# Giving up 31 of the 40 unread identity transposes of an eight-core attention kernel

**Profile.** How to read it: one execution, slowest core, us unless ns; L and a number is a source line. 1 busy time by engine, 2 the same in 40 slices (tenths; PEclk the granted TensorE clock), 3 DMA queues, 4 the chain that set the end, 5 groups by cost and what they waited for, 6 DMA issues and landing times.

```text
span 246.4 us, 4620 instructions; the slowest of 8 cores (244.5 to 246.4 us)
## 1 busy us (share of the span) xinstructions
PE 231.7 (94%) x1554; PEld 178.3 (72%) x1554; DVE 165.6 (67%) x273; ACT 86.1 (35%) x124; POOL 6.2 (3%) x11
## 2 busy tenths in 40 slices
PE   0799999999999999999999999999999999979991
PEld 0689899675799958999578754536546788767880
DVE  0696996529998687999989887867342111787762
ACT  2473531213544234444431134345346250024310
POOL 0004000000000000000000000020000000000000
PEclk9999999999999999999999999999999999999998
DMA  5899999499998169980498866999999220000112
GB/s 131 248 350 305 343 339 311 115 275 300 338 317 309 63 170 262 313 259 24 141 254 263 279 186 188 286 299 314 327 333 343 102 72 16 0 0 4 43 43 86
DMA packets 15638, 51.42 MB, mean 209 GB/s; under 512 B 2128, under 2 KB 2640, under 8 KB 15568
## 3 DMA queue, kind: packets, MB, share of 16 engines
q1 hardware_dynamic: 15472, 51.07, 66.0%
q10 hardware_dynamic: 144, 0.07, 0.2%
HBM read 50.08 MB, written 1.05 MB: 208 GB/s over the span
## 4 chain that ended last, share of the span: by engine, by line
PE 93%; DMA 3%; DVE 2%; issue 1%; DVEq 0%
PE bank L604 12%; PE bank L606 12%; PE bank L605 12%; PE bank L746 12%; PE bank L679 6%; PE score_banks L714 3%; PE score_banks L765 3%; PE bank L765 3%; PE score_banks L766 3%; PE score_banks L769 3%; PE bank L766 3%; PE bank L769 3%; DMA ident<-in_ident 3%; PE bank L847 2%; PE bank L838 2%; PE bank L732 2%
## 5 line engine op out<-in xcount | busy, mean ns | idle before, releaser
L604 PE MATMUL bank<-x_hi,w_hi 128*128 128x256 f32 x248 | 71.4, 288 | 0.0
L606 PE MATMUL bank<-x_hi,w_lo 128*128 128x256 f32 x248 | 70.1, 283 | 0.0
L605 PE MATMUL bank<-x_lo,w_hi 128*128 128x256 f32 x248 | 70.1, 283 | 0.0
L867 ACT CAST w_hi<-w_raw 128x1024 fp32r<-128x1024 f32 (+1 forms) x32 | 32.7, 1021 | 51.1 <-DMA w_raw<-in_weights 25.9
L604 PEld LDWEIGHTS bank<-x_hi,w_hi 128*128 128x128 f32 x248 | 47.5, 191 | 3.6 <-issue 3.6
L605 PEld LDWEIGHTS bank<-x_lo,w_hi 128*128 128x128 f32 x248 | 47.5, 192 | 0.0
L606 PEld LDWEIGHTS bank<-x_hi,w_lo 128*128 128x128 f32 x248 | 47.5, 191 | 0.0
L1015 DVE TENSOR_TENSOR w_lo<-w_raw,w_hi 128x1024 fp32r<-128x1024 f32 (+1 forms) x32 | 37.4, 1185 | 0.0
L1142 DVE TENSOR_TENSOR vw_lo<-bank,vw_hi 128x512 fp32r<-128x512 f32 x32 | 21.7, 688 | 21.3 <-ACT vw_hi L925 20.9
L746 PE MATMUL bank<-w_raw,values 128*64 128x512 f32 x128 | 30.6, 603 | 0.0
L925 ACT CAST vw_hi<-bank 128x512 fp32r<-128x512 f32 x32 | 18.6, 586 | 33.7 <-PE bank L746 22.7
(11 more groups left out here) (142 smaller groups left out, 286.9 us busy)
## 6 DMA issues: line engine op xcount, KB each, us to landing
w_raw<-in_weights SPq DMA_DIRECT2D x86, 512.0 KB, 7.9
rows<-in_x SPq DMA_DIRECT2D x2, 512.0 KB, 7.3
w_raw<-in_weights SPq DMA_DIRECT2D x4, 256.0 KB, 9.5
x<-in_x SPq DMA_DIRECT2D x2, 512.0 KB, 8.5
out_y<-w_raw SPq DMA_DIRECT2D x4, 256.0 KB, 2.0
w_raw<-in_bias SPq DMA_DIRECT2D x1, 512.0 KB, 3.4
rows<-in_scales SPq DMA_DIRECT2D x1, 384.0 KB, 10.1
context<-in_ctx_t SPq DMA_DIRECT2D x1, 256.0 KB, 9.2
```

The lines of the kernel that those rows point to most:

```text
L604: pe.matmul(acc, hi, rhs_hi, start=first, stop=False)
L605: pe.matmul(acc, hi, rhs_lo, start=False, stop=False)
L606: return pe.matmul(acc, lo, rhs_hi, start=False, stop=last)
L867: nc.scalar.copy(split_of(w_hi, step)[:, cols], raw_of(step)[:, cols]).then_inc(act_high, 1)
```

**Old kernel.**

| what | value |
|---|---|
| time, median of 3 runs | 249.15 us |
| profiled execution: its own time / span of its slowest core (core 3) | 247.92 / 246.4 us |
| TensorE matmuls (PE), busy | 231.7 us (94%) |
| VectorE (DVE), busy | 165.6 us (67%) |
| ScalarE (ACT), busy | 86.1 us (35%) |
| mean granted TensorE clock, over the cores | 0.996 to 1.000 |
| identity transposes never read, 40 at L847, median of one | 273 ns |
| transposes of x at L613 (9.9 to 13.1 us), one | 357 to 421 ns |
| transposes of the new x at L776 (213.2 to 219.7 us), one | 270 to 288 ns |
| waits of PE, all that the view lists: L847 for the identity; L800, L796, L813, L838 in the tail | 7.9; 0.6, 0.5, 0.4, 0.2 us |

**Reference program.**

```python
def reference(x, ctx, mask, g_xattn, g_ffn, wq, wk, wv, wo, weight, bias, gate_w, in_scale, out_scale):
    # attention: 32 heads of 128 for q, 8 for k and v, 64 context rows
    h = layernorm(x)
    q, k, v = h @ wq, ctx @ wk, ctx @ wv          # heads split, k and v repeated 4 times
    q, k = rope(q), rope(k)
    attn = softmax(q @ k.T / sqrt(128) + mask)
    x = x + tanh(g_xattn) * ((attn @ v) @ wo)
    # routed layer with the signs of the weight
    h = layernorm(x)
    routing = softmax(h @ gate_w.T)               # 8 experts
    y = (h * (routing @ in_scale)) @ sign(weight).T * (routing @ out_scale) + bias
    return x + tanh(g_ffn) * y
```

**Change tried.** The steps W2.3 and W3.5 behind the turning of x and W4.9 and W5.14 in the tail are taken off the list; W0.9 stays. The other steps keep their order. The lines of the list from the second on are only broken anew.

```diff
 ORDER_OF_WORK = """
-    W0.9 X0 X1 W2.3 W3.5 k0 H0.0 H0.1 H1.0 H1.1 H2.0 q0.0 J q0.1 q1.0 B k1 ...
+    W0.9 X0 X1 k0 H0.0 H0.1 H1.0 H1.1 H2.0 q0.0 J q0.1 q1.0 B k1 ...
...
-    PV0.14 PV1.11 s2 PV0.15 PV1.12 PV1.13 PV1.14 Y0 PV1.15 L0 s3 G0 W4.9 R0 Y1 I0 W5.14 L1 s4 O0 s5 s6 F0.0.0 G1 ...
+    PV0.14 PV1.11 s2 PV0.15 PV1.12 PV1.13 PV1.14 Y0 PV1.15 L0 s3 G0 R0 Y1 I0 L1 s4 O0 s5 s6 F0.0.0 G1 ...
```

More of the change, by code:

```diff
@@ L55 @@
 ORDER_OF_WORK = """
[L56 to L62, removed]
+    W0.9 X0 X1 k0 H0.0 H0.1 H1.0 H1.1 H2.0 q0.0 J q0.1 q1.0 B k1 q1.1 q2.0 q2.1 q3.0 q3.1 q4.0 q4.1 k2 k3 k4 k5 k6 k7 q5.0 KF q5.1 v0 v1 S0
+    v2 v3 S1 U0 q6.0 q6.1 q7.0 q7.1 T0 q8.0 q8.1 q9.0 U1 S2 v4 v5 v6 v7 q9.1 S3 VF T1 q10.0 U2 q10.1 q11.0 T2 q11.1 q12.0 U3 q12.1 q13.0 T3
+    S4 o0.0 o0.1 o1.0 q13.1 S5 o1.1 U4 q14.0 q14.1 o2.0 T4 q15.0 U5 o2.1 S6 q15.1 T5 o3.0 o3.1 o4.0 PV0.0 U6 PV0.1 PV0.2 o4.1 o5.0 o5.1 T6
+    o6.0 S7 o6.1 o7.0 U7 PV0.3 PV0.4 o7.1 o8.0 o8.1 T7 o9.0 o9.1 o10.0 PV1.0 PV1.1 PV1.2 o10.1 o11.0 o11.1 PV0.5 PV1.3 o12.0 o12.1 o13.0
+    PV1.4 PV1.5 o13.1 o14.0 o14.1 PV1.6 PV1.7 s0 PV1.8 o15.0 o15.1 PV1.9 PV1.10 PV0.6 PV0.7 PV0.8 PV0.9 PV0.10 PV0.11 PV0.12 s1 PV0.13
+    PV0.14 PV1.11 s2 PV0.15 PV1.12 PV1.13 PV1.14 Y0 PV1.15 L0 s3 G0 R0 Y1 I0 L1 s4 O0 s5 s6 F0.0.0 G1 F0.0.1 R1 F0.1.0 I1 s7 F0.1.1 O1
+    F1.0.0 F1.0.1 F1.1.0 F1.1.1
 """
```

**Predicted.** The prediction took TensorE, busy for 94% of the span, to bound the kernel. 0.5 us gained at the start and nothing in the tail gave 249.15 - 0.5 = 248.65, say 248.7 us, 8 times in 10 within 247.7 to 252.0.

**Outcome.** The edit cost 0.6% of the run time.

| | before | after |
|---|---|---|
| time, median of 10 runs each | 248.47 us (247.73 to 249.53) | 249.91 us (249.46 to 251.23) |
| ratio | | 1.006, 95% interval 1.0036 to 1.0084 |
| profiled execution: slowest core / all cores | 246.4 / 244.5 to 246.4 us | 249.7 / 244.7 to 249.7 us |
| mean granted TensorE clock of the cores | 0.996 to 1.000 | 0.967 to 0.987 |
| from the end of the last PV product to the start of the signed product, mean of 8 cores | 9.04 us | 9.30 us |

31 transposes fewer, and the kernel is 0.6% slower: 1.44 us by the medians. The instructions of VectorE, ScalarE, GpSimd and SyncE stand in the same order as before; only TensorE's list has changed. In three of the executions behind this text (268.8, 273.0 and 279.4 us) two to four cores of one die ran markedly longer at a lower clock, and the ratios and the mean spans of a core leave them out.

A forecast was written before the change was run, and what follows sets the result against it.

The forecast's parts named there:

- What bounds the tail: Tail: the 9 stand in a wait for the routing's exponential, the 14 before VectorE's low parts; nothing is gained.
- the clock would stay full: Tail: losing 2.9 us of TensorE work, likelier no clock fall, since no wait reaches about 4 us.
- that risk: Tail: clock falls to 1.2 GHz between 218 and 222 us, about 251.7 us; slower by over 1% given 0.30.
- The gain of 0.5 us at the start: Start: first context product begins 0.96 us earlier, the next, after the cast, at about 14.7 instead of 15.23.
- That TensorE carries the gain through the stream: Between start and tail: TensorE waits for nothing the profile lists, so the start's 0.5 us shows at the end.
- The smaller risk: Whole kernel: the orders of VectorE and ScalarE, worked out from all steps, change with the list; no size given.

**Why the prediction was wrong.**

**What bounds the tail: right at full clock.** The prediction said that the tail's 23 transposes lie in waits for ScalarE and VectorE, so that taking them away moves nothing. With a full clock that holds: on the one core of the kernel after whose clock fell only as the signed product began (start 223.9 us, fall 224.0), the way to it took the same 9.04 us as before.

**The step that failed: that the clock would stay full was taken as the likelier outcome.** This rested on the end of the kernel before, where TensorE idled altogether and its clock stayed full for about 4 us (3.2 to 5.2 over the cores). From this I argued that no wait in the tail gets that long, so that the clock would more likely stay full. In the kernel after it fell all the same, on all eight cores, with no single wait in the tail over 1.65 us. An entirely idle stretch told how late the fall comes after the last work, and nothing of how much thin work keeps it away. That no row showed a stretch this thin I had written myself, and it should have weighed more than the length of single waits.

**The main cause** is the tail's clock: without its 23 transposes the granted clock fell to 0.50, that is 1.2 GHz, for 3.4 to 10.2 us on each core, and the signed product ran at half speed at first. The tail, from the last PV product to the last signed product, took 25.74 us on average over the cores before and 27.13 after: 1.38 us more, against 1.44 measured in the medians (on the slowest core of the profiled execution it took 1.8 more). With the transposes of the start put back and those of the tail still out, the kernel took 250.10 us, 1.0062 of the kernel before, and the clock fell on all eight cores. With those of the tail put back and those of the start out, no core fell, the tail took 25.74 us and the kernel 249.14 us, 1.0025 with an interval that reaches 1.

**The size of that risk** was put at 1 us ahead of the signed product and 2 to 2.5 us in it, 251.7 us in all. Measured: 0.26 and 1.12 us on average, 0.3 and 1.5 on the slowest core. The slowed turning and first scales were hidden under VectorE's chain: its first low part for the signed product ended 8.8 us after the last PV product on every core, before and after. The 0.3 us came from the last steps ahead of the signed product, the second half of the logits and the output scales. They wait for VectorE too (until 7.6 us), and at 1.2 GHz, on seven of the eight cores, the scales ended at 9.54 us in place of 8.83. In the signed product the low clock was put at 4 to 5 us. On those seven cores it had fallen well before, and over all eight only 1.3 to 3.7 us of it, 2.55 on average, lay in that product. Half of 2.55 is close to the 1.12 measured.

**The gain of 0.5 us at the start** was over-sized. The context product did start earlier, 0.2 to 0.5 us behind the turning of x on average in place of 0.85. But the next product waits for the cast of the first half of the weights: behind the turning of x it began after 1.81 us at best with the transposes, and after 1.44 without. The prediction let it start 0.1 us after the cast had ended and so arrived at half a microsecond; it started 0.25 us after, on nearly every core without the transposes. At best 0.37 us is there, and where the attention ends 0.14 to 0.36 of it: from the turning of x to the last PV product the quickest core took 202.2 us in each of the four kernels with the start's transposes, 202.06 with those alone given up and 201.84 with all 31.

**That TensorE carries the gain through the stream** failed too. That it waits for nothing between start and tail was read from one core, and others of the same execution did wait there. Over all the kernels the slowest cores took 204.1 to 206.2 us with the transposes, 204.5 and 204.9 without. On the quickest TensorE idled for under 0.1 us in that stretch, on the slowest for 3.0, most of it waiting for weights to land or to be split. The metric reads the slowest core, and with the start's transposes given up alone it shows no gain: 1.0025, interval 0.9999 to 1.0051. The mean span of a core shows none either, 245.5 us with and without them.

**The smaller risk**, that VectorE's and ScalarE's orders change with the list, did not come true: they are the same.

**What to carry to other kernels.**

Matmuls that nobody reads may be holding the clock. Before taking them out, look at TensorE's work over the thin stretch as it will be, not only at the length of its waits, and price as much of the dense work behind it at half speed as the low stretch can reach. Where several hollows follow one another, half a filling can be as slow as none: with the 9 transposes alone left in the tail the kernel was 0.5% slower, with the 14 alone 0.9%, with neither 0.6%, and the intervals overlap. Work taken off the start of eight cores is worth only what the slowest core, held up by its own transfers, lets through; here that was nothing that could be measured.

**What the runs showed of the hardware.**

- The clock fell to 1.2 GHz with TensorE never idle for more than 1.65 us at a stretch, in a tail with matmuls on either side of each wait. The Trainium skill, in "TensorE: Matmul & The Clock Gate", section "HAM oscillation — how this bites in real kernels", tells of re-throttling between bursts that wait for DMA. Here the waits were for the other engines and shorter, and the outcome was the same.
- When it fell differed among cores that ran the same list: 2.4 to 9.2 us after the last PV product in the kernel after, and for 3.4 to 10.2 us.
- One core of the kernel after also ran at 1.2 GHz near the start, from 14.8 us for 3.4 us, behind a wait of 1.98 us for weights. With the same start and the tail's transposes in place none of eight cores did in the profiled execution, so how often that happens, and whether the start's eight transposes guard against it, stays open.
- The granted clock read 1.00 from 8 to 12 us on the slowest core of the kernel before, though the transposes of x in it took 421 ns, and those of the new x 272 ns later on. In a stretch at 0.50, with only the 9 given up, transposes took 421 to 435 ns. So at the start of a trace the durations told of the low clock, and the row of the granted clock did not.
